# Nine instead of thirteen tiles of a second interaction layer expanded by TensorE, the rest loaded

**Trace summary.** One profiled execution on the slowest core, in us unless ns is written; L12 is line 12 of the kernel. 1 busy time (PEld: TensorE's weight loads), 2 busy tenths in 40 slices (PEclk: granted clock), 3 DMA queues, 4 the chain that ended last, 5 costly groups with the idle time before them and its releaser, 6 DMA issues. The chain is left out here.

```text
span 462.2 us, 4571 instructions
## 1 busy us (share of the span) xinstructions
PE 403.8 (87%) x1238; PEld 229.4 (50%) x1238; DVE 362.8 (79%) x369; ACT 198.2 (43%) x252; POOL 319.2 (69%) x232
## 2 busy tenths in 40 slices
PE   0001959999999999999999999989999999979996
PEld 0001524554465555556555555546557565655563
DVE  6222658979958888999779777999874988998994
ACT  1104012327432751465156524734564447656443
POOL 5787777775848667886888878832478268729662
PEclk9999988999999999999999999999999999999999
DMA  3756959999998988899999979988957999998910
GB/s 64 146 85 146 152 63 244 238 171 210 221 235 186 226 205 192 191 228 243 237 209 215 219 183 206 232 227 212 220 128 186 236 230 236 241 258 213 237 38 2
DMA packets 41726, 87.95 MB, mean 190 GB/s; under 512 B 15836, under 2 KB 21275, under 8 KB 41700
## 3 DMA queue, kind: packets, MB, share of 16 engines
q1 hardware_dynamic: 28693, 80.48, 70.9%
q0 software_dynamic: 5120, 1.32, 7.9%
q10 hardware_dynamic: 7887, 5.86, 5.4%
HBM read 86.34 MB, written 1.28 MB: 190 GB/s over the span
## 5 line engine op out<-in xcount | busy, mean ns | idle before, releaser
L540 POOL TENSOR_TENSOR zl<-ring,zh 128x1024 fp32r<-128x1024 f32 x60 | 142.5, 2389 | 83.0 <-ACT zh L1022 78.9
L526 POOL DMA_INDIRECT G<-in_emb,idx_all x160 | 161.5, 1010 | 48.2 <-issue 41.7
L662 DVE TENSOR_TENSOR ring<-p_n,ring 128x1024 f32<-128x1024 f32 x147 | 174.0, 1217 | 0.9
L1022 ACT ACTIVATE zh<-ring 128x1024 fp32r<-128x1024 f32 x81 | 85.3, 1056 | 133.3 <-DVE ring L662 130.2
L833 PE MATMUL p_h<-ring,w2s 128*128 128x512 f32 x264 | 124.6, 602 | 6.3 <-DVE ring L662 5.4
L833 PE MATMUL p_n<-placed,w1s 125*128 125x512 f32 (+2 forms) x192 | 92.0, 603 | 0.0
L662 DVE TENSOR_TENSOR placed<-xa,p_x 125x1024 f32<-125x1024 f32 (+2 forms) x45 | 54.7, 1216 | 37.0 <-PE p_x L812 37.0
L833 PEld LDWEIGHTS p_h<-ring,w2s 128*128 128x128 f32 x264 | 50.6, 193 | 56.0 <-issue 44.3
L833 PE MATMUL p_h<-zh,w2l 128*128 128x512 f32 x178 | 68.2, 464 | 1.6 <-DVE zh L625 1.6
L812 PE MATMUL p_x<-stack,put 103*125 103x512 f32 (+3 forms) x116 | 52.5, 534 | 9.7 <-DVE stack L635 9.3
L833 PE MATMUL p_h<-zh,w2h 128*128 128x512 f32 x178 | 56.0, 396 | 0.0
(11 more groups left out here) (113 smaller groups left out, 303.0 us busy)
## 6 DMA issues: line engine op xcount, KB each, us to landing
ring<-xs_scratch SPq DMA_DIRECT2D x294, 256.0 KB, 5.6
xa<-xs_scratch ACTq DMA_DIRECT2D x21, 156.0 KB
G<-in_emb,idx_all POOLq DMA_INDIRECT x160
xs_scratch<-xT ACTq DMA_DIRECT2D x16, 64.0 KB
dw_sb<-in_dw SPq DMA_DIRECT2D x4, 200.0 KB
xa<-xs_scratch SPq DMA_DIRECT2D x3, 156.0 KB
xa<-in_dw ACTq DMA_DIRECT2D x2, 156.2 KB
xa<-xs_scratch ACTq DMA_DIRECT2D x7, 32.0 KB
```

Source lines behind the costliest of these rows:

```text
L526: nc.gpsimd.indirect_dma_start(G[:, b % 2, DIM * f:DIM * (f + 1)], None, emb[:, :], bass.IndirectOffsetOnAxis(idx_all[:, b, f:f + 1], 0)). ...
L540: nc.gpsimd.tensor_tensor(low_of(s), z_of(s), high_of(s).bitcast(F32), ALU.subtract).then_inc(s_low_pool, 1)
L662: nc.vector.tensor_tensor(z_of(s), by, x, ALU.mult).then_inc(s_z, 1)
L1022: nc.scalar.activation(high_of(s), z_of(s), ACT.Copy).then_inc(s_zh, 1)
```

**Timings so far.**

| | before |
|---|---|
| time, median of 3 runs | 464.21 us (463.79 to 464.5) |
| the profiled execution: its time, its span | 464.01 us, 462.2 us |
| busy TensorE (matmul) | 403.8 us, 87% |
| busy VectorE | 362.8 us, 79% |
| busy GpSimd | 319.2 us, 69% |
| busy ScalarE | 198.2 us, 43% |
| DMA | 87.95 MB, mean 190 GB/s |

**Computes.**

```python
e = emb_table[feat_index]                       # 512 x 39 x 16
flat = e.reshape(e.shape[0], -1)
linear_part = flat @ linear_w + linear_b
x0 = e
h1 = relu(einsum('bhd,bmd,ohm->bod', x0, x0, conv_w1) + conv_b1[None, :, None])
nxt, hi1 = jnp.split(h1, 2, axis=1)             # 64 and 64
h2 = relu(einsum('bhd,bmd,ohm->bod', nxt, x0, conv_w2) + conv_b2[None, :, None])
res = jnp.concatenate([hi1, h2], axis=1).sum(axis=2)
y = relu(_bn(flat @ deep_w1 + deep_b1, bn_g1, bn_b1))
y = relu(_bn(y @ deep_w2 + deep_b2, bn_g2, bn_b2))
return jnp.concatenate([linear_part, res, y], axis=1) @ out_w + out_b
```

**Change tried.** Four L2 tiles, one each in blocks 0, 1, 3 and 4, change from "p" to "d". With them some places of x tiles and splits are moved (in block 3 one split goes from GpSimd to VectorE), six instead of five loads are issued before the queue waits for the second block's scratch, and two steps of the deep network's end stand one place earlier in block 7.

```diff
-X_AT = {0: [6, 7, 10, 12, 14, 16], 1: [4, 9, 10, 12, 13, 16], 2: [0, 2, 4, 8, 9, 13], 3: [0, 2, 5, 8, 10, 13],
-        4: [0, 2, 5, 8, 10, 13], 5: [0, 4, 7, 9, 12, 14], 6: [0, 2, 4, 6, 8, 10], 7: []}
-P_AT = {0: [22, 24, 25], 1: [20, 23], 2: [20, 25], 3: [17, 20, 25], 4: [17, 20, 25], 5: [], 6: [], 7: []}
-
-DVE_LOW = {-1: [], 0: [2, 9, 13, 25], 1: [1, 8, 15, 23], 2: [16, 20, 22, 25], 3: [20, 25], 4: [20, 25],
+X_AT = {0: [6, 7, 10, 12, 14, 16], 1: [4, 9, 10, 12, 13, 16], 2: [0, 2, 4, 8, 10, 13], 3: [0, 2, 5, 8, 10, 13],
+        4: [0, 2, 6, 8, 10, 13], 5: [0, 4, 7, 9, 12, 14], 6: [0, 2, 4, 6, 8, 10], 7: []}
+P_AT = {0: [24, 25], 1: [23], 2: [20, 25], 3: [20, 25], 4: [20, 25], 5: [], 6: [], 7: []}
+
+DVE_LOW = {-1: [], 0: [2, 9, 13, 25], 1: [1, 8, 14, 23], 2: [16, 20, 22, 25], 3: [20, 24, 25], 4: [20, 25],
            5: [1, 8, 15, 16], 6: [1, 12, 19, 22], 7: [0, 2, 9, 10, 17, 23]}
-POOL_LOW = {-1: [], 0: [], 1: [5, 6, 11, 17, 21], 2: [1, 3, 7, 11, 24], 3: [1, 3, 7, 11, 16, 21, 24],
+POOL_LOW = {-1: [], 0: [], 1: [5, 6, 11, 17, 21], 2: [1, 3, 7, 11, 24], 3: [1, 3, 9, 11, 16, 21],
             4: [1, 3, 7, 11, 16, 21, 24], 5: [3, 5, 11, 13, 17, 19, 21, 22, 23, 24, 25],
...
-FIRST_LOADS = 5
-END = [(7, 16), (7, 4), (7, 15), (7, 15), (7, 16), (7, 16)]
+FIRST_LOADS = 6
+END = [(7, 16), (7, 3), (7, 15), (7, 15), (7, 16), (7, 16)]
...
-D2E = [(7, 14), (7, 13), (7, 14), (7, 15)]
+D2E = [(7, 14), (7, 13), (7, 14), (7, 14)]
```

**Effect.** Run time stayed within half a per cent, down by 0.4%.

The changed kernel takes 462.69 us (median; 461.67 to 465.12) beside 464.82 us for the kernel before, measured alternately with it. The ratio is 0.996, with a 95% interval of 0.995 to 0.9971: faster by 0.4%, 1.9 us of 464.82. The forecast was 460.9 us, a gain of 3.3 us. Direction and range held; the gain was little more than half of the forecast.

The account below looks back on a forecast made before the run. TensorE was taken to bound the kernel where the change acts. From 464.2 us, 3.8 us came off for four placements and 0.5 us went back on for added loads: 460.9 us, between 458.6 and 464.8.

Parts of the forecast that it names:

- the step that failed: Early loads before the wait for the second block's scratch: the sixth load was put at zero cost.
- The argument that loads run ahead of their use: Ring loads: VectorE's products waited 0.9 us in all, the load queue 144.5 us for buffers; most added loads should fit.
- The bound: Blocks 0 to 4: TensorE, busy 190.8 of 192 us from 92 to 284 us, sets the pace; savings there count almost fully.
- The two terms of the forecast gain: Whole kernel: 3.8 us saved by four placements fewer on TensorE, 0.5 us taken back for four added ring loads.
- The four placements: TensorE in blocks 0, 1, 3 and 4: 0.94 us for each tile removed, 3.8 us saved for four.
- The four added loads: Ring: four more 512 KB tiles, 2.5 us of transfer each, mostly fitting; 0.5 us of the gain taken back.
- The rival: Blocks 0 and 1: ring runs dry, TensorE waits 2 x 2.5 us plus knock-on, ending near 466 us; chance of slower 0.18.

**Why the prediction was right in its direction and too high in the gain.**

**The main cause: one early load ate part of the gain.** Four placements fewer on TensorE took 3.2 us off the kernel, and a late start of block 0's L2 gave up to 2.0 us back. The start is late because the change also lets six tiles instead of five be loaded before the queue waits for block 1's scratch. The prediction put that at zero, and that is the step that failed: the kernel took 462.69 us, 1.8 us more than the 460.9 us forecast, of which 0.6 us lie in the time before (464.82 us in these runs, 464.2 us where the forecast started). The loads run on the DMA engines that also carry GpSimd's gathers for block 1, the fetches of its embedding rows. With five loads in the kernel before, the gathers were in when TensorE came to transpose them at 60.16 us. In the changed kernel TensorE waited 2.46 us for them, and block 0's first L2 contraction moved from 67.83 to 69.84 us. The sixth load alone, put into the kernel before, made it 1.3 us slower (1.0028 of the time before, interval 1.0016 to 1.004); with it taken out again, the changed kernel took 461.93 us, 0.9921 of the time before instead of 0.996. So it costs 1.3 to 1.8 us by the ratios; the medians of the changed kernel with and without it are only 0.8 us apart. The 2.0 us of the two profiles is more than that: with five loads the wait can be there too (2.14 us in the profile of the changed kernel, 0.42 us in that of the kernel before with the new table of placed tiles alone).

**The view left out the stretch that mattered.** The prediction read the stretches from 92 to 284 us, where the removed placements lie. The early loads act at 40 to 57 us. What else is on the DMA engines there, gathers issued until 57 us for transposes at 60 us, would have shown that the step has a price. The argument that loads run ahead of their use was true for the loads; the gathers beside them were the transfer without slack.

**The bound was right.** The prediction held that TensorE sets the pace where the placements are removed, so that work taken off it comes off the end. From 92 to 284 us TensorE stayed full (191.1 of 192 us), and the kernel got shorter by about the work taken from it. From the first L2 contraction to the end of the span it takes 391.6 instead of 394.4 us in the changed kernel, and on average 391.5 us in the five profiles with the new table of placed tiles instead of 394.7 us in the three with the old: 3.2 us, beside a forecast of 3.3 us for the whole. With four early loads in both, where the profiles show at most 0.22 us of waiting for the gathers, the new tables took 461.15 us and the old ones 464.23 us, 3.1 us apart.

**The two terms of the forecast gain were each a little off.** The four placements were put at 3.8 us from the mean of all thirteen; the busy time of the group fell from 12.2 to 8.9 us, so 3.3 us. The four added loads were charged 0.5 us; VectorE waited 2.6 us for ring tiles in the changed kernel, but no wait of TensorE for the ring's loads stands in the trace. By these figures the errors cancel, which is luck; but TensorE's whole busy time fell by only 2.2 us (403.8 to 401.6 us), so the split between the terms is good to about a microsecond, and the 3.2 us are the firmer number.

**The rival did not come.** The prediction's strongest way to a slower kernel had the ring run dry in blocks 0 and 1 and an end near 466 us. The DMA engines did become the trouble, but in front of the ring's use: it was the gathers that came late. On how that happens, the Trainium skill's page "DMA: Bandwidth & Descriptors", section "Queues, rings and completion order", states that each DMA engine takes turns between the queues that have work for it, a packet at a time. By that rule loads slow the gathers without stopping them. This case's traces agree in that: from 53 to 56 us 131 gather packets moved with the loads all but done, and 83 with 0.64 MB of loads moving beside them. The turns themselves are seen in none of the views here.

**What stays open.** In the eight traces block 1's transposes, which need its gathers, start the later the later the early loads end (all but one pair), but not by as much. The loads' last packet ended at 51.5 and 52.1 us with four tiles loaded early, at 53.8, 54.6 and 54.8 us with five, 57.1 and 57.9 us with six and 60.3 us with seven; the transposes started at 59.53 and 60.00, 60.16, 60.08 and 61.53, 62.17 and 62.75, and 62.87 us. So a seventh tile raised the wait of the changed kernel only to 2.96 us and its time to 0.9971 of the time before (0.9952 to 0.999), not by the 2.4 us that 512 KB take at the 222 GB/s of 53 to 56 us. Why so little is open, and so is what put two starts 1.45 us apart (60.08 and 61.53 us) whose loads ended within 0.2 us. That the wait differs between executions of one and the same kernel is likely from the two groups of times of the changed kernel with five early loads (460.23 to 461.21 and 462.65 to 462.82 us), but it was traced in one execution of each kernel only. The moved places of x tiles and splits have no effect that these runs can show: the kernel before with the table of placed tiles alone took 0.9946 (0.993 to 0.9961) of the time before, the whole change with five loads 0.9921 (0.990 to 0.9943).

**What to carry to other kernels.**

When a change issues transfers earlier, look at what else is in flight on the same DMA engines at that moment and who waits for it with little slack; a load that is early for its own user can be in the way of another's. Cut the traces at a point that every variant passes and compare the stretches on either side: here it separated a gain of 3.2 us from a start that came 2.0 us late. A constant that a diff changes in passing is a term of the sum with a price of its own.

**What the runs showed of the hardware that was not expected.**

A DMA share near 1 need not mean that much data moves. From 56 to 60 us in the changed kernel, with the loads nearly done, the gathers took 91.2% of the 16 engines' time to move 0.04 MB (DMA queues):

```profile
q0 software_dynamic: 143, 0.04, 91.2%
q1 hardware_dynamic: 16, 0.03, 2.8%
```

In these 4 us a share of 0.94 stands for a mean of 17 GB/s, and from 236 to 284 us one of 1.01 stands for 231 GB/s. Nor is the time of a gather packet a fixed one: it is 0.41 us here (0.912 x 16 x 4 us / 143), and from 53 to 56 us, beside the loads, 0.13 us (0.229 x 16 x 3 us / 83). A packet of the loads took 0.20 us there (0.837 x 16 x 3 us / 197), with some 3 KB in it. What the gather packets wait for when they take longer is not shown.
